# Layer 0 scan inputs shared with GpSimd, FFN modulation ahead of the residual's end, and layer 3 keys and values read from PSUM

### Which function is being tuned?

```python
# layer 0 mixer, the scan
def step(h, inp):
    u_t, dt_t, B_t, C_t = inp
    dA = jnp.exp(-dt_t[..., None] * A)
    h = dA * h + (dt_t * u_t)[..., None] * B_t[:, None, :]
    y = jnp.einsum('bdn,bn->bd', h, C_t)
    return (h, y)
...
y = _bound(ys + x * D);  y = _bound(y * silu(z));  return y @ W_out.T
# layer 0 FFN
h = _layernorm(x, axis=-1) * (1 + cb) + sb
h = silu(fp4_linear(h, w_gate)) * fp4_linear(h, w_up)
x = x + gb * fp4_linear(h, w_down)
# layer 3 mixer: heads attend to heads of the same token
scores = jnp.einsum('bsnd,bsmd->bsnm', q, k) / HEAD_DIM ** 0.25
attn = jnp.einsum('bsnm,bsme->bsne', softmax(scores), v)
a = attn1 - lam * attn2          # then rms norm, ln_w, ln_b, Wo
```

### Which lines change?

In the scan, the inputs of every fourth step are multiplied by GpSimd in SBUF, from a B row that ScalarE copies there, and the decays of that step go to PSUM instead. The D skip products go in one by one, and the last chunk of the projection uses bank 0. The FFN's inputs lie in hT, GpSimd modulates all chunks, the last two chunks are normalised behind the first quantisation, and TensorE waits for x no more. In layer 3, products, keys and values are kept in PSUM for VectorE; copies go to SBUF for GpSimd, which takes 12 score products instead of 14 and 5 weighted products instead of 6; four buffers replace two.

```diff
+        brows = free[:, 2 * S:2 * S + 2 * CH].rearrange("p (z n) -> p z n", z=2)
+        gin = free[:, 2 * S + 2 * CH:2 * S + 4 * CH].rearrange("p (z n) -> p z n", z=2)
...
+        def y_bank(b, hf):
+            return 0 if b == B - 1 and hf else 3
+        def by_gpsimd(q):
+            return q % per_n == per_n - 1
...
-                if q + 2 < NQ:
+                if NB_ <= q + 2 < NQ and not by_gpsimd(q + 2):
                     b_row(q + 2)
                 k, r = divmod(q, per_n)
-                if r < CPB and k + 1 < B * DS:
+                if r < ROW3 and k + 1 < B * DS:
                     bank3 = c_row(k + 1, r)
...
-                if q + 1 < NQ:
+                if q + 1 < NQ and not by_gpsimd(q + 1):
                     multiply(q + 1)
...
+                    if by_gpsimd(q):
+                        dv.wait_ge(gp_inputs, k + 1)
+                        operands = ps[:, q % NB_, :], gin[:, k % 2, :]
+                    else:
+                        dv.wait_ge(inputs, nth(q) + 1)
+                        operands = dA[:, q % SL, :], ps[:, q % NB_, :]
...
-                    dv.tensor_tensor_scan(hs[:, q % SL, :], dA[:, q % SL, :], ps[:, q % NB_, :],
+                    dv.tensor_tensor_scan(hs[:, q % SL, :], *operands,
...
-            for c in range((B - 1) * CPB, NCH):
-                normalise(1, c)
...
+            def multiply(k):
+                b, n, e, hf = steps[k * per_n + per_n - 1]
+                t0 = b * S + hf * CH
+                gp.wait_ge(crow, ROW3 * (k + 1))
+                gp.wait_ge(rows_step, ROWS * (b + 1))
+                if k >= 2:
+                    gp.wait_ge(scanned, (k - 1) * per_n)
+                gp.tensor_tensor(gin[:, k % 2, :], dtu[:, e, t0:t0 + CH], brows[:, k % 2, :],
+                                 ALU.mult).then_inc(gp_inputs, 1)
...
+                if by_gpsimd(q) and k + 1 < B * DS:
+                    multiply(k + 1)
...
-        hm = sb("f0_hm", [P, NT, D], ctx=ctx)
+        hm = hT[:].rearrange("p (t d) -> p t d", d=D)
...
-            vector_modulate()
...
             quantise_h(0)
+            for c in range(EARLY, NCH):
+                normalise(1, c)
             quantise_h(1)
...
         def gpsimd():
-            for g in range(1, NG):
+            for g in range(NG):
+                if g == EARLY:
+                    for c in range(EARLY, NCH):
+                        deviations(1, c)
...
         def tensor():
-            x_ready(pe, 1)
             pe.wait_ge(f0_quant, 7)
...
+        rotated = lambda t, k: ps[:, ROT + t % ROT, k * 2 * D:(k + 1) * 2 * D].rearrange("p (h d) -> p h d", d=D3)
+        v_ps = lambda t: ps[:, t // TPC, t % TPC * D:(t % TPC + 1) * D].rearrange("p (h e) -> p h e", e=E3)
...
-        score_pool = lambda t, c: c == 1 and t % 6 != 5
-        weigh_pool = lambda t: t % 5 in (1, 3)
+        score_pool = lambda t, c: c == 1 and t % 4 != 3
+        weigh_pool = lambda t: t % 3 == 1
...
+            keys = qk[:, t % ROT] if score_pool(t, c) else rotated(t, 0)
...
-            v_ = v[:, t].rearrange("p m e -> p e m").unsqueeze(1).to_broadcast([P, H3, E3, H3])
+            v_ = (v[:, t] if weigh_pool(t) else v_ps(t)).rearrange("p m e -> p e m").unsqueeze(1).to_broadcast([P, H3, E3, H3])
...
-                dv.tensor_tensor(qk[:, z], qk[:, z], qr[:, z], ALU.add).then_inc(rot_out, 1)
...
+                dv.tensor_tensor(qk[:, t % ROT, 0:NQ], rotated(t, 0)[:, 0:NQ], qr[:, z, 0:NQ], ALU.add).then_inc(rot_out, 1)
+                dv.tensor_tensor(rotated(t, 0)[:, NQ:], rotated(t, 0)[:, NQ:], qr[:, z, NQ:], ALU.add).then_inc(rot_out, 1)
```

More of the change, by code:

```diff
@@ L374, in layer0_mixer @@
         twice = gs[:].rearrange("p s n -> p (s n)")
-        cs = xp[:].rearrange("p e b n -> p (e b n)")[:, 0:2 * S].rearrange("p (z n) -> p z n", z=2)
+        free = xp[:].rearrange("p e b n -> p (e b n)")
+        cs = free[:, 0:2 * S].rearrange("p (z n) -> p z n", z=2)
+        brows = free[:, 2 * S:2 * S + 2 * CH].rearrange("p (z n) -> p z n", z=2)
+        gin = free[:, 2 * S + 2 * CH:2 * S + 4 * CH].rearrange("p (z n) -> p z n", z=2)
         xz_mm, xz_x, xz_z = sem("xz_mm"), sem("xz_x"), sem("xz_z")
-        l0_const, l0_wog = sem("l0_const"), sem("l0_wog")
+        l0_const, l0_wog, gp_inputs = sem("l0_const"), sem("l0_wog"), sem("gp_inputs")
         conv, silu, u_ready = sem("conv"), sem("silu"), sem("u_ready")
@@ L403, in layer0_mixer, with nth @@
         per_b, per_n = NQ // B, ET * CPB
+        ROW3 = 3
+        def y_bank(b, hf):
+            return 0 if b == B - 1 and hf else 3
+        def by_gpsimd(q):
+            return q % per_n == per_n - 1
+        def nth(q):
+            return (per_n - 1) * (q // per_n) + q % per_n
         def tensor_project():
@@ L493, in tensor_scan, with skip_product, c_row @@
             pe.wait_ge(u_ready, 2 * NCH)
-            def y_start(b):
+            pe.wait_ge(dt_out, ET * NCH)
+            def skip_product(b, e, hf):
+                t0 = b * S + hf * CH
                 pe.wait_ge(l0_const, SKIP)
-                if b == 0:
-                    pe.wait_ge(dt_out, ET * NCH)
-                else:
+                if b > 0:
                     pe.wait_ge(y_step, YSTEP * (b - 1) + ET)
[L501 to L506, removed]
+                pe.matmul(ps[:, 4 + e * CPB + hf, :], skip[:, e, :], u[:, e, t0:t0 + CH], start=True, stop=False)
+            def c_row(k, i):
                 b, n = divmod(k, DS)
+                row, hf = (DS + n, i) if i < CPB else (n, CPB - 1)
                 pe.wait_ge(l0_const, SEL)
@@ L510, in c_row @@
                 pe.wait_ge(*bank3)
-                pe.matmul(ps[:, 3, :], sel[:, DS + n, :], bc3[:, b * S + hf * CH:b * S + (hf + 1) * CH],
+                pe.matmul(ps[:, 3, :], sel[:, row, :], bc3[:, b * S + hf * CH:b * S + (hf + 1) * CH],
                           start=True, stop=True).then_inc(crow_mm, 1)
-                return crow, 2 * k + hf + 1
+                return crow, ROW3 * k + i + 1
             def b_row(q):
@@ L521, in b_row @@
                           start=True, stop=True).then_inc(brow, 1)
[L523 to L527, removed]
+            for q in range(NB_):
+                b_row(q)
+            for i in range(ROW3):
+                bank3 = c_row(0, i)
             for q in range(NQ + LAG):
-                if q + 2 < NQ:
+                if NB_ <= q + 2 < NQ and not by_gpsimd(q + 2):
                     b_row(q + 2)
                 k, r = divmod(q, per_n)
-                if r < CPB and k + 1 < B * DS:
+                if r < ROW3 and k + 1 < B * DS:
                     bank3 = c_row(k + 1, r)
@@ L536, in tensor_scan @@
                     b, n, e, hf = steps[p]
+                    if n == 0:
+                        skip_product(b, e, hf)
                     pe.wait_ge(times_c, p + 1)
@@ L545, in tensor_scan @@
                         for hf in range(CPB):
-                            pe.wait_ge(*bank3)
+                            bank = y_bank(b, hf)
+                            if bank == 3:
+                                pe.wait_ge(*bank3)
                             for t in range(TPC):
@@ L549, in tensor_scan @@
                                 for e in range(ET):
-                                    i = pe.matmul(ps[:, 3, t * P:(t + 1) * P], u[:, e, t0:t0 + P], wog[:, b, e, :],
+                                    i = pe.matmul(ps[:, bank, t * P:(t + 1) * P], u[:, e, t0:t0 + P], wog[:, b, e, :],
                                                   start=e == 0, stop=e == ET - 1)
@@ L663, in multiply @@
                 t0 = b * S + hf * CH
-                dv.wait_ge(brow, q + 1)
+                dv.wait_ge(brow, nth(q) + 1)
                 dv.wait_ge(rows_step, ROWS * (b + 1))
@@ L758, in decay, with c_row @@
                 ac.wait_ge(rows_step, ROWS * (b + 1))
-                if q >= SL:
-                    ac.wait_ge(scanned, q - SL + 1)
-                ac.activation(dA[:, q % SL, :], dt[:, e, t0:t0 + CH], ACT.Exp,
-                              scale=negA[:, e, n:n + 1]).then_inc(decayed, 1)
[L764 to L768, removed]
+                if by_gpsimd(q):
+                    dst = ps[:, q % NB_, :]
+                    ac.wait_ge(scanned, q - NB_ + 1)
+                else:
+                    dst = dA[:, q % SL, :]
+                    if q >= SL:
+                        ac.wait_ge(scanned, q - SL + 1)
+                ac.activation(dst, dt[:, e, t0:t0 + CH], ACT.Exp,
+                              scale=negA[:, e, n:n + 1]).then_inc(decayed, 1)
+            def c_row(k, i):
+                ac.wait_ge(crow_mm, ROW3 * k + i + 1)
+                if i < CPB:
+                    if k >= 2:
+                        ac.wait_ge(times_c, (k - 1) * per_n)
+                    dst = cs[:, k % 2, i * CH:(i + 1) * CH]
+                else:
+                    if k >= 2:
+                        ac.wait_ge(gp_inputs, k - 1)
+                    dst = brows[:, k % 2, :]
```

(99 more changed lines are left out.)

6 lines of the change are left out of this document (2 added, 4 removed).

### Where does the old version spend its time?

The page is one execution under the profiler, slowest core; times in us unless marked ns, Lnnn a source line. Parts: engine busy times, 40 slices in busy tenths (PEclk is TensorE's granted clock), DMA queues, the critical chain, the costliest instruction groups (busy, mean ns, idle before and its releaser), DMA issues.

```text
span 1356.9 us, 17699 instructions
## 1 busy us (share of the span) xinstructions
PE 956.2 (70%) x5129; PEld 560.0 (41%) x5129; DVE 967.2 (71%) x1766; ACT 537.3 (40%) x1059; POOL 569.6 (42%) x557
## 2 busy tenths in 40 slices
PE   6967777877356676479999999858994450066882
PEld 5322223322235453223334433248994220056772
DVE  7969999999889737585777775173443999983223
ACT  3265453554022243404666667524553100032332
POOL 1015674777420133410111111115774769725774
PEclk9977899999777897756999999768997755567997
DMA  8000000000000110521121210051112000001113
GB/s 272 0 1 0 1 0 1 1 0 1 0 1 1 70 55 0 124 52 23 37 38 37 36 37 2 1 219 36 49 46 74 0 1 0 0 32 34 47 49 105
DMA packets 29437, 50.30 MB, mean 37 GB/s; under 512 B 8354, under 2 KB 16048, under 8 KB 28322
## 3 DMA queue, kind: packets, MB, share of 16 engines
q1 hardware_dynamic: 23202, 37.79, 9.9%
q0 software_dynamic: 4992, 9.28, 2.5%
q10 hardware_dynamic: 1152, 2.10, 0.4%
HBM read 38.50 MB, written 13.50 MB: 38 GB/s over the span
## 4 chain that ended last, share of the span: by engine, by line
PE 40%; DVE 30%; issue 14%; DMA 6%; POOL 5%; ACT 3%; SPq 1%; DVEq 0%; ACTq 0%; POOLq 0%
PE ps L2486 7%; PE ps L1648 6%; PE ps L1633 5%; PE ps L1585 5%; PE ps L2495 4%; DVE ps L666 4%; DMA sb_f_inq<-moe_h,sb_f_toki 3%; DVE sb_hs L687 2%; DVE sb_l_mxp L1762 2%; DVE sb_xn L165 2%; PE ps L1589 1%; DVE sb_stats L142 1%; PE ps L438 1%; DVE sb_l_pr L2097 1%; DMA sb_f_rows<-moe_y 1%
## 5 line engine op out<-in xcount | busy, mean ns | idle before, releaser
L1762 DVE TENSOR_REDUCE sb_l_mxp<-ps 128x2 f32<-128x1024 f32 (+3 forms) x152 | 173.9, 1166 | 68.8 <-PE ps L1585 66.9
L795 POOL TENSOR_TENSOR sb_gs<-sb_hs,sb_xp 128x512 f32<-128x512 f32 x128 | 163.8, 1281 | 122.3 <-DVE sb_hs L687 114.0
L1705 ACT ACTIVATE sb_l_pT<-ps 128x512 f32<-128x512 f32 (+3 forms) x256 | 113.3, 507 | 102.8 <-PE ps L1633 100.2
L538 PE MATMUL ps<-sb_gs,sb_ident 128*128 128x512 f32 x256 | 138.5, 624 | 0.9 <-POOL sb_gs L795 0.9
L2486 PE MATMUL ps<-sb_f_xT,sb_f_shared 128*128 128x128 f32 x936 | 121.3, 281 | 0.0
L2486 PEld LDWEIGHTS ps<-sb_f_xT,sb_f_shared 128*128 128x128 f32 x936 | 114.6, 197 | 0.0
L2551 POOL DMA_INDIRECT moe_y<-sb_f_yb,sb_f_rowi x78 | 79.4, 1018 | 47.1 <-issue 30.5
L761 ACT ACTIVATE sb_dA<-sb_dt,sb_negA 128x512 f32<-128x512 f32 x128 | 88.0, 714 | 24.2 <-DVE sb_hs L687 24.1
L2546 POOL DMA_INDIRECT sb_f_inq<-moe_h,sb_f_toki x78 | 76.5, 980 | 39.3 <-issue 26.8
L666 DVE TENSOR_TENSOR ps<-sb_dtu,ps 128x512 f32<-128x512 f32 x128 | 85.8, 671 | 8.3 <-PE ps L520 8.1
L520 PE MATMUL ps<-sb_bc,sb_sel 96*128 96x512 bf16 x128 | 50.8, 398 | 52.6 <-DVE sb_hs L687 52.6
(11 more groups left out here) (376 smaller groups left out, 2020.4 us busy)
## 6 DMA issues: line engine op xcount, KB each, us to landing
sb_sw_f_in<-w_f_in SPq DMA_DIRECT2D x2, 2048.0 KB, 10.4
sb_sw_f_out<-w_f_out SPq DMA_DIRECT2D x2, 2048.0 KB, 14.0
sb_l_qk<-spill SPq DMA_DIRECT2D x18, 192.0 KB
sb_l_qk<-spill SPq DMA_DIRECT2D x54, 64.0 KB
spill<-sb_l_parts SPq DMA_DIRECT2D x12, 256.0 KB, 4.7
moe_y<-c_f_zero SPq DMA_DIRECT2D x1, 2048.0 KB, 9.2
sb_sw_f_up<-w_f_up SPq DMA_DIRECT2D x1, 2048.0 KB, 13.2
moe_h<-sb_f_rows SPq DMA_DIRECT2D x8, 256.0 KB, 5.4
```

Source lines behind the costliest of these rows:

```text
L538: pe.matmul(ps[:, 4 + e * CPB + hf, :], ident[:], gs[:, p % SL, :], start=False, stop=n == DS - 1).then_inc(acc, 1)
L795: gp.tensor_tensor(gs[:, q % SL, :], hs[:, q % SL, :], cs[:, k % 2, hf * CH:(hf + 1) * CH], ALU.mult).then_inc(times_c, 1)
L1705: ac.activation(pT[e % 3][:, h, 0:width], ps[:, 4 + n_bank % 3, 0:width], ACT.Exp, scale=L2_SCALE).then_inc(exped, 1)
L1762: dv.tensor_reduce(dst, src, AX_X, ALU.max).then_inc(max_out, 1)
```

### How long did it take before?

| what | number |
|---|---|
| busy: PE, DVE, ACT, POOL | 956.2, 967.2, 537.3, 569.6 us |
| L687 DVE scan, 64 with a start value, 64 from zero | 1267, 1206 ns |
| L666 DVE multiply of inputs, x128 | 671 ns |
| L795 POOL multiply by C, x128 | 163.8 us, 1281 ns |
| L761 ACT decays, x128; L768 ACT copy of C rows, x64 | 714, 596 ns |
| 100 to 300 us (scan): DVE busy, POOL busy | 194.7, 129.5 us of 200 |
| 1100 to 1200 us (layer 3): DVE busy, PE busy | 94.0, 18.4 us of 100 |

### What was predicted before the run?

The prediction took VectorE to bound all three places changed; scan 18 us, scan-to-FFN stretch 13 us and layer 3 14 us sum to 45 us, giving 1306 us, with 1291 to 1324 us to hold 8 times in 10.

### What happened to the run time?

The kernel now needs 2.9% less time.

The kernel after takes 1310.05 us, the median of 5 runs (1306.46 to 1325.33), against 1350.66 us before. The ratio is 0.9708, with a 95% interval of 0.9636 to 0.9780. That is faster, as forecast, and inside the range.

What follows compares the result with a forecast made beforehand.

Steps and rivals of the forecast that it cites:

- The scan, forecast as 18 us: Scan: one of four VectorE multiplies goes, so four steps take 6.4 us instead of 6.96 us, saving 18 us over 32 groups.
- The price of a group: Scan: four steps take 6.4 us instead of 6.96 us, with GpSimd's five multiplies taking 6.35 us.
- the path by which the prediction said the kernel could become slower: Scan: GpSimd becomes the limit and the C and B ring stalls ScalarE and TensorE; 49 us lost, near 1373 us.
- The slack of over one step in GpSimd's queue: Scan: GpSimd's queue has slack of more than one step, so four steps were taken as 6.4 us.
- The tail, forecast as 13 us: Between scan and FFN: waits and normalisations leave the path, 12 us, plus 1 us for a less disturbed first quantisation.
- The split: Between scan and FFN: 12 us from an earlier first quantisation, 1 us from less of GpSimd beside it.
- Layer 3, forecast as 14 us: Layer 3: eleven products with v at 1.23 us replace ten at 2.63 us; with other score and sum changes, 14 us.
- The mechanism: Layer 3: VectorE and GpSimd slow each other in SBUF; a PSUM operand takes VectorE's product from 2628 ns to 1.23 us.

### Why was the prediction right, and where a term of it was not?

**What bounds the kernel.** The prediction took VectorE as the limit in the scan, in the tail of layer 0's mixer and in layer 3's mixer, and that held: 1350.66 us became 1310.05 us, 40.6 us less, where 45 us were forecast. The main cause is that VectorE stopped waiting for GpSimd in SBUF in layer 3, next to work that left VectorE's path in the tail of layer 0; the scan gave the least. Put back one at a time, the old layer 3 made the kernel 1327.8 us, over 16 us more, an unshared scan 1314.0 us, about 3 us more, and both together 1333.4 us, which is still 16.5 us below the kernel before beside it.

**The scan, forecast as 18 us, is the mis-sized step.** The price of a group was right: four steps took 6.36 us instead of 6.96 us, with 6.4 us forecast. The step that failed is the multiplication of that gain by all 32 groups. Only 22 groups reached the pace, which gives 13 us instead of 18 us. One group took 9.26 us, 2.3 us over the old pace, since GpSimd also had 2.67 us of deviations (a power for the layer norm) to make there and no idle time left to make them in; before, it idled 0.44 to 0.51 us ahead of each multiply. The delay went through the bank of the C and B rows to ScalarE, TensorE and VectorE, which is the path by which the prediction said the kernel could become slower, in one group instead of in all. The first six groups lasted 59.4 us with sharing (57.7 us in a second profile) against 55.3 us without; what costs them that was not isolated. From first to last scan that leaves 243.2 us against 250.5 us in the kernel with an unshared scan, 7.3 us (8.6 us by the second profile). The slack of over one step in GpSimd's queue, on which the prediction relied, holds in the steady groups and did not cover an extra 2.67 us.

**What then became of the scan's 7 us stays open.** The totals with and without sharing differ by 2.5 to 4 us, were not measured side by side, and their intervals overlap. In the two profiles at 1310.5 us (shared) and 1311.5 us (not), 6.8 us of lead at the filler products, matmuls that open the FFN, are 3.9 us at the first maximum of layer 2's mixer and 1.0 us at the end. The FFN's last stretch of 10 us ran at a granted clock of 0.59 in the shared one against 0.85 in the other, near half speed (1.2 GHz) against mostly 2.4 GHz, with TensorE busy 8.9 us against 7.8 us; in the 10 us ahead of it TensorE had been busy 4.1 us in both. The five profiles with sharing took 198.0 to 199.5 us from filler products to layer 2; the two of the new kernel without it took 195.2 and 196.6 us, and the kernel before 197.0 us. That fits a part of the gain being lost to the clock there, but nothing shows why sharing would move the clock, and no run isolated it.

**The skip products were left out of the sum.** Issued one by one, they let the scan start: VectorE waited 5.40 us for the third B row in the kernel before, and the first group fell from 12.48 to 7.70 us with the unshared scan. Part of that is given back at the change of the batch's halves, where the pause is 23.4 us instead of 21.4 us. There each chunk's 16 matmuls of the projection took 1.95 and 2.05 us, at a granted clock of 1.00 (2.4 GHz), while they followed 5.37 us of skip products, and 3.78 and 3.72 us, at 0.51 (1.2 GHz), once they followed an idle stretch of 6.17 us. In all the unshared scan stretch was 250.5 us against 253.8 us before. No run put the skip products back alone.

**The tail, forecast as 13 us, was right at the first quantisation, and part of it was given back behind.** The first quantisation of the FFN came 24.0 us behind the last scan instead of 33.2 us, and took 5.2 us instead of 9.0 us without GpSimd's work on layer 1's constants beside it: 9.2 + 3.8 = 13 us. The split was off, 12 and 1 us having been forecast. The normalisations that were moved behind it cost 4.2 us there, in a place where VectorE had idled 3.6 us for ScalarE before. GpSimd's constants moved too: the second quantisation, beside which they now fall, took 7.5 us instead of 5.3 us, and the third came 56.1 us behind the last scan instead of 64.2 us, so 8.1 us were left there. At the first maximum of layer 2's mixer 8.0 to 12.5 us were left in the profiles of the new kernel and of those with parts put back (11.0 us with the tail and the skip products alone). With those two alone the kernel took 1333.35 us, 16.5 us less than the kernel before. The parts of the tail (bank 0, GpSimd's modulation, the moved normalisations) were not run one by one.

**Layer 3, forecast as 14 us, gave 17.7 us.** The mechanism was named and it held: VectorE's product with v went from 2628 to 1221 ns, which is 26.3 us for ten against 13.4 us for eleven. Beyond the forecast, VectorE's two squarings of the attention's output (128x1024, ahead of the rms norm) fell from 2186 to 1220 ns in the mean. With v read from SBUF in an otherwise unchanged kernel it was 2728 ns, and the kernel 1324.8 us, over 13 us more; with the decays of the shared scan steps in SBUF a scan took 2.25 us instead of 1.28 us, and the kernel 1332.9 us. The Trainium skill, "SBUF — State Buffer", section "SBUF: two separate sides", says that a VectorE instruction with two SBUF inputs and a GpSimd instruction that reads SBUF exclude each other through a shared port, the later one waiting for the earlier to finish. The traces agree: the 2.25 us scan began while GpSimd's multiply was under way, and ended 1.08 us behind the end of that multiply.

### What carries over to other kernels?

When VectorE and GpSimd work side by side on float32 data, give each VectorE instruction with two tensor operands at most one in SBUF and the other in PSUM; here one operand's place was worth over 13 us, and without it a quarter of the input multiplies moved to GpSimd made the scan slower (7.35 us for four steps) than no sharing at all (6.96 us). That alone does not free every instruction: a VectorE instruction with a single tensor operand in SBUF, 128x512, took 1.37 us beside a GpSimd product of two SBUF operands and 0.43 us without one. When work is moved to an engine until it has no idle time, look for every other job in its queue in that stretch, since each of them now falls on the path. Size a gain per step by the steps that run at the steady pace, not by all of them. And where work is only moved in time on one engine, look for what it meets in its new place: the constants that no longer slowed the first quantisation slowed the second.

### What did the runs show of the hardware that was not expected?

- GpSimd pays for the meeting too: its sum of 128x512 elements, operands in SBUF, took 1267 ns beside products with a PSUM operand and 2793 ns in the mean beside products with both operands in SBUF.
- The deviations of one chunk, 128x4 elements to a power, take GpSimd 1.04 us, nearly as long as its multiply of 128x512 elements (1.28 us).
- Two profiles of the same kernel took 259.2 and 252.9 us for layer 2's mixer at granted clocks of 0.89 and 0.91, and their spans differ by 13.6 us. The first scan started at 86.6 to 90.9 us in the eight profiles, with kernels of the new scan code at both ends of that range, and the four matmuls of one projection ahead of it took 1.98 us in some and 3.77 us in others. A difference of a few microseconds between two profiles is therefore to be read in the stretch that was changed, not in the span.
